# An eight-layer sequence model on eight cores: first local-attention stack with query units packed across sequences, a tick of four quarters, and the softmax's sum divided out of the output

**Profile.** The page is one execution under the profiler, slowest core; times in us unless marked ns, Lnnn a source line. Parts: engine busy times, 40 slices in busy tenths (PEclk is TensorE's granted clock), DMA queues, the critical chain, the costliest instruction groups (busy, mean ns, idle before and its releaser), DMA issues. The chain is left out here.

```text
span 5069.7 us, 83035 instructions; the slowest of 8 cores (4932.8 to 5069.7 us)
## 1 busy us (share of the span) xinstructions
PE 3974.9 (78%) x30084; PEld 2320.4 (46%) x30084; DVE 2983.7 (59%) x4628; ACT 2421.4 (48%) x4964; POOL 2350.7 (46%) x2277
## 2 busy tenths in 40 slices
PE   5587777868998559858687798797887878688777
PEld 2122223322332237533476576574665657455455
DVE  5888862468885654354564564664636556266643
ACT  4556552146664136510465565564655555322655
POOL 0699960007772126503464464562735546132633
PEclk7678897875556668767677777786777878677877
DMA  1000000000000000030122122121221212100000
GB/s 38 0 0 1 0 3 19 9 3 1 0 0 5 0 19 1 7 127 17 64 80 91 36 74 87 44 85 60 83 84 55 75 62 65 57 3 1 23 19 3
DMA packets 88087, 178.16 MB, mean 35 GB/s; under 512 B 17767, under 2 KB 34351, under 8 KB 85506
## 3 DMA queue, kind: packets, MB, share of 16 engines
q1 hardware_dynamic: 86722, 169.71, 10.3%
q0 software_dynamic: 960, 3.15, 0.2%
HBM read 122.47 MB, written 50.33 MB: 34 GB/s over the span
## 5 line engine op out<-in xcount | busy, mean ns | idle before, releaser
L462 PE MATMUL L_attn_Y<-L_attn_hC,ident 128*128 128x512 f32 x768 | 585.8, 865 | 70.3 <-POOL L_attn_hC L552 69.1
L3066 POOL TENSOR_TENSOR L_ffn_l_t<-L_ffn_l_t 128x512 f32<-128x512 f32 x328 | 424.4, 1294 | 168.5 <-DVE L_ffn_l_t L3098 168.5
L2859 PE MATMUL L_ffn_l_A<-L_ffn_w_high,L_ffn_h_high 128*128 128x512 f32 x496 | 278.3, 561 | 139.8 <-DVE L_ffn_l_t L3098 74.8
L3072 POOL TENSOR_TENSOR L_ffn_l_t<-L_ffn_l_t,L_ffn_l_rn 128x512 f32<-128x512 f32 x328 | 342.5, 1044 | 49.0 <-POOL L_ffn_l_rn L3068 0.9
L486 ACT ACTIVATE L_attn_dA<-L_attn_dt,L_attn_A 128x512 f32<-128x512 f32 x384 | 265.2, 691 | 206.1 <-DVE L_attn_h L630 201.6
L545 POOL TENSOR_TENSOR L_attn_dBx<-L_attn_dtx,L_attn_BS 128x512 f32<-128x512 f32 x256 | 321.3, 1280 | 0.1
L462 PEld LDWEIGHTS L_attn_Y<-L_attn_hC,ident 128*128 128x128 f32 x768 | 155.0, 246 | 310.5 <-issue 155.0
L3124 DVE TENSOR_TENSOR x_window<-x_window,L_ffn_l_A 128x128 f32<-128x128 f32 (+3 forms) x80 | 21.6, 270 | 448.6 <-PE L_ffn_l_A L2936 448.6
L2880 PE MATMUL L_ffn_l_T<-ident,L_ffn_l_t 128*128 128x128 f32 x1312 | 239.4, 314 | 50.5 <-POOL L_ffn_l_t L3072 47.8
L630 DVE TENSOR_TENSOR_SCAN L_attn_h<-L_attn_dA,L_attn_h,L_attn_dBx 128x512 f32<-128x512 f32 x192 | 241.6, 1278 | 46.4 <-ACT L_attn_dA L486 24.4
L630 DVE TENSOR_TENSOR_SCAN L_attn_h<-L_attn_dA,L_attn_dBx 128x512 f32<-128x512 f32 x192 | 232.7, 1219 | 58.5 <-issue 30.8
(11 more groups left out here) (441 smaller groups left out, 10365.6 us busy)
## 6 DMA issues: line engine op xcount, KB each, us to landing
L_ffn_l_vs<-L_ffn_vd SPq DMA_DIRECT2D x552, 128.0 KB
L_ffn_vd<-L_ffn_l_vn SPq DMA_DIRECT2D x64, 512.0 KB, 2.9
w_L_ffn_wqkv<-in_L_ffn_wqkv SPq DMA_DIRECT2D x6, 1536.0 KB, 6.5
w_L_ffn_wo<-in_L_ffn_wo SPq DMA_DIRECT2D x6, 512.0 KB, 7.0
w_L_ffn_tabs<-in_L_ffn_tabs SPq DMA_DIRECT2D x6, 512.0 KB, 8.0
w_L_ffn_w<-in_L_ffn_w SPq DMA_DIRECT2D x8, 384.0 KB, 3.1
L_ffn_vd<-L_ffn_l_vn SPq DMA_DIRECT2D x8, 384.0 KB, 3.0
x<-in_xT SPq DMA_DIRECT2D x1, 2048.0 KB, 9.1
```

Of the source, the lines that this page charges most:

```text
L462: nc.tensor.matmul(Y[o][:, half(s)], chip.ident[:, :], hC[:, k % HC, :], start=state(s) == 0, stop=state(s) == NS - 1).then_inc(Y_ps, 1)
L2859: mm = nc.tensor.matmul(out, h[:, b, tokens], w[:, columns], start=i == 0, stop=i == 2)
L3066: nc.gpsimd.tensor_tensor(here, here, t2[:, g % 2, :, :, :], ALU.add).then_inc(sum_in, 1)
L3072: nc.gpsimd.tensor_tensor(flat, flat, rn[:, g % GRING, :].unsqueeze(2).broadcast_to([P, GH, HD]), ALU.mult).then_inc(final_in, 1)
```

**Timings so far.**

- time, median of 3: 5008.27 us (4982.88 to 5062.92)
- profiled execution, slowest core (6): 5069.7 us
- profiled execution, cores 0 to 3: 4932.8 to 4955.4 us, mean granted TensorE clock 0.80
- profiled execution, cores 4 to 7: 5048.4 to 5069.7 us, mean granted clock 0.73
- busy on core 6, whole span: PE 78%, DVE 59%, ACT 48%, POOL 46%
- stack `L2_ffn` on core 6: from about 2,420 to 4,370 us of the span

**Reference program.**

```python
DIM, DEPTH, HEADS, DIM_HEAD, WINDOW = 128, 6, 16, 64, 32; INNER = 1024
def attn_layer(x, Wqkv, qs, ksc, Wo):          # x: 4 x 1024 x 128, tokens shifted by one in half the features
    q, k, v = heads(split(x @ Wqkv, 3))
    q, k = l2norm(q) * qs, l2norm(k) * ksc
    q = q * cos * scale + rotate_half(q) * sin * scale
    k = k * cos / scale + rotate_half(k) * sin / scale
    # each block of 32 queries sees its own block and the one before it
    sim = where(i < j or i > j + 32 or before the start, -max, einsum(q, k) * 8)
    return heads_joined(softmax(sim) @ v) @ Wo
for i in range(DEPTH):
    x = attn_layer(shift_tokens(x), Wqkv[i], q_scale[i], k_scale[i], Wo[i]) + x
    x = ffn_layer(shift_tokens(x), ln_g[i], ln_b[i], W1[i], b1[i], W2[i], b2[i]) + x
```

**Modification.** Queries and keys of the four sequences lie one behind the other in groups of 32, and units of four groups are cut from that row of groups, over the borders of sequences; a unit of queries that spans two is first copied together by GpSimd (`join`). With n groups of queries in each sequence there are then n units of queries and n + 1 of keys. Rotary tables and masks are laid out by the host for each pattern of a unit. The tick has four quarters, one projection group in each, with the other work of all engines given places among them; `A` has four banks instead of two, and the mix writes into the banks of the scores, whose own two are gone. The two small ScalarE steps of the inverse norm take two groups at once. The weights stay unnormalized: VectorE multiplies the mixed output by the reciprocal while it takes it out of PSUM, where ScalarE had copied it. The output projection comes one tick later, and the next layer's `wqkv` is loaded during attention.

```diff
+def patterns(n_groups):
+
+    return n_groups // math.gcd(n_groups, PER_UNIT)
...
+    NQ, NK = groups_of(n_q, window)
+    Q_PATTERNS, K_PATTERNS = patterns(NQ), patterns(NK)
+    NU, LAG, AHEAD, VRING, TRING, KRING, QRING = NQ, 4, 2, 2, 5, 4, TOK // P // PAIRS
+    CUT = NK * G
+    used = slice(WIN - CUT, WIN)
...
+    def groups_in(n):
+        return [(s, s // NQ, s % NQ) for s in range(n * PER_UNIT, (n + 1) * PER_UNIT)]
...
+    key_of = lambda s: s + s // NQ
...
+        for u in ((0, 1) if n == 0 else (n + 1,)):
+            groups += [(True, u, part) for part in range(PARTS)]
+        groups += [(False, n, part) for part in range(PARTS)]
         last_group.append(len(groups))
...
+    NG, FIRST = len(groups), last_group[0]
+    slots_at = lambda n: list(range(FIRST)) if n == -AHEAD else list(range(FIRST + PER_UNIT * (n + AHEAD - 1), FIRST + PER_UNIT * (n + AHEAD)))
+    ticks = range(-AHEAD, NU + AHEAD)
+    exists = lambda n: 0 <= n < NU
+    values_at = lambda n: n + AHEAD if n + AHEAD <= NU else None
...
-        A, T, S, O = [[psum(ctx, nc, f"{tag}_{n}{i}", [P, CH]) for i in range(2)] for n in "ATSO"]
...
+        A = [psum(ctx, nc, f"{tag}_A{i}", [P, CH]) for i in range(4)]
+        T, S = [[psum(ctx, nc, f"{tag}_{n}{i}", [P, CH]) for i in range(2)] for n in "TS"]
...
             def project(g):
-                b, of_k, start, _, _, part, _ = groups[g]
+                of_k, u, part = groups[g]
                 first = INNER * of_k + part * CH
-                pe.wait_ge(h_low_in, b + 1)
+                if of_k:
+                    pe.wait_ge(h_low_in, (PER_UNIT * u + PER_UNIT - 1) // NK + 1)
+                    high, low = h_high[:, u * P:(u + 1) * P], h_low[:, u * P:(u + 1) * P]
+                elif u in split_units:
+                    k = split_units.index(u)
+                    pe.wait_ge(joined_in, 4 * (k + 1))
...
                 free_A(("g", g))
-                product(A[place_A["g", g] % 2][:, :], b, start, slice(first, first + CH)).then_inc(proj_ps, 1)
...
-                b, start, ng = unit(n)
...
+                need(pe, o_in, 2 * (n - 1))
...
-                    for g in range(ng):
-                        k0 = start + g * G - window - k_first
+                    for g, (s, _, _) in enumerate(groups_in(n)):
+                        k0 = key_of(s) % (KRING * PER_UNIT) * G
+                        ways = [(0, k0, KEYS)] if k0 + KEYS <= KRING * P else [(0, k0, G), (G, 0, KEYS - G)]
                         for r in range(2):
...
             def turn_weights(n):
-                pe.wait_ge(norm_in, n + 1)
+                pe.wait_ge(exp_in, n + 1)
...
             def mix(n):
                 pe.wait_ge(pt_in, 2 * (n + 1))
-                pe.wait_ge(v_spread, spread_after[n + 1])
+                pe.wait_ge(v_spread, 16 * 2 * PER_UNIT * (n + 1))
+                pe.wait_ge(less_in, 2 * min(n + 2, NU))
                 need(pe, o_in, 2 * n)
...
-                            mm = nc.tensor.matmul(O[r][g * G:(g + 1) * G, h * HD:(h + 1) * HD],
+                            mm = nc.tensor.matmul(S[r][g * G:(g + 1) * G, h * HD:(h + 1) * HD],
...
-            def project_out(n):
...
+            def project_out(n, i):
+                pe.wait_ge(ot_in, 2 * n + i + 1)
+                if i == 0:
+                    free_A(("o", n))
+                for h in range(i * HALF_PAIRS, (i + 1) * HALF_PAIRS):
...
+            for n in ticks:
+                for k, g in enumerate(slots_at(n)):
+                    if g < NG:
+                        project(g)
+                    if k == 0 and exists(n):
+                        scores(n)
+                    if 0 <= g - LAG < NG:
                         turn_group(g - LAG)
-                    if k == 1 and n >= 1:
+                    if k in (0, 1) and exists(n - 2):
+                        project_out(n - 2, k)
+                    if k == 1 and exists(n - 1):
+                        turn_weights(n - 1)
+                    if k in (2, 3) and values_at(n) is not None:
+                        values(values_at(n), k - 2)
+                    if k == 2 and exists(n - 1):
                         mix(n - 1)
-                if n + AHEAD == NU - 1:
-                    for g in range(len(groups) - LAG, len(groups)):
-                        turn_group(g)
-                if n >= 1:
-                    if n + AHEAD >= NU:
-                        mix(n - 1)
-                    turn_outputs(n - 1)
-                for u in values_at(n + 1):
-                    for part in range(PARTS):
-                        values(u, part)
-                if n >= 1:
-                    project_out(n - 1)
+                    if k == 3 and exists(n - 1):
+                        turn_outputs(n - 1)
...
+            def inverse_norms(j):
+                act.wait_ge(ssq_in, 2 * j + 2)
+                need(act, final_in, 2 * j - 2)
+                here = rn[:, j % 2, :, :]
+                nc.scalar.activation(here, ssq[:, j % 2, :, :], ACT.Ln, scale=2.0 ** 30, bias=chip.eps[:, 2:3]).then_inc(ln_in, 1)
+                act.wait_ge(ln_in, j + 1)
+                nc.scalar.activation(here, here, ACT.Exp, scale=-0.5, bias=chip.eps[:, 3:4]).then_inc(rn_in, 1)
...
-            def outputs(n):
-                act.wait_ge(av_ps, n + 1)
-                need(act, ot_ps, 2 * n)
-                for r in range(2):
-                    nc.scalar.activation(o[0:rows(n), :, r, :], by_head(O[r], n), ACT.Copy).then_inc(o_in, 1)
...
+            def scale(g):
                 pool.wait_ge(sum_in, g + 1)
-                pool.wait_ge(cap_in, g + 1)
-                flat = here.rearrange("p h a c -> p h (a c)")
-                nc.gpsimd.tensor_tensor(flat, flat, rn[:, g % GRING, :].unsqueeze(2).broadcast_to([P, GH, HD]), ALU.mult).then_inc(final_in, 1)
-
-            def share(n):
-                here = p[0:rows(n), n % 2, :, :, :]
-                by = rec[0:rows(n), n % 2, :, :].unsqueeze(3).broadcast_to([rows(n), PAIRS, 2, KEYS])
-                pool.wait_ge(rec_in, n + 1)
-                nc.gpsimd.tensor_tensor(here, here, by, ALU.mult).then_inc(norm_in, 1)
...
+            def join(k):
+                n = split_units[k]
+                pool.wait_ge(h_low_in, pieces(n)[-1][0] + 1)
+                for b, _, size, to in pieces(n):
+                    at = (key_of(PER_UNIT * n + to // G) + 1) * G
+                    nc.gpsimd.tensor_copy(x_high[:, k, to:to + size], h_high[:, at:at + size]).then_inc(joined_in, 1)
+                    nc.gpsimd.tensor_copy(x_low[:, k, to:to + size], h_low[:, at:at + size]).then_inc(joined_in, 1)
+
...
-            def less_maximum(n):
...
+            def less_maximum(n):
                 need(dve, pt_ps, 2 * (n - 1))
...
+            def outputs(n):
+                dve.wait_ge(av_ps, n + 1)
+                dve.wait_ge(rec_in, n + 1)
+                need(dve, ot_ps, 2 * n)
+                for r in range(2):
+                    by = rec[:, n % 2, :, r].unsqueeze(2).broadcast_to([P, PAIRS, HD])
+                    nc.vector.tensor_tensor(o[:, :, r, :], by_head(S[r]), by, ALU.mult).then_inc(o_in, 1)
...
+            for n in ticks:
+                for k, g in enumerate(slots_at(n)):
+                    if k == 2 and exists(n - 2):
+                        add_out(n - 2)
+                    if k == 3 and exists(n - 1):
+                        outputs(n - 1)
...
-                    rotate(g)
+                    if g < NG:
+                        rotate(g)
...
-                    if k == 1 and n >= 0:
+                    if k == 0 and exists(n):
+                        maximum(n)
+                    if k == 1 and exists(n):
+                        less_maximum(n)
+                    if k == 3 and exists(n):
                         total(n)
...
-            def ffn_loads(sp):
+            def attention_loads(sp):
                 for n in ffn_names:
                     sp.dma_start(t[n][:], dram[n][l]).then_inc(ffn_in, 16)
-
-            grouped_attention(chip, f"{tag}_l{l}", t, heads, window, n_out + 1, a_sems, 3 + l, ffn_loads)
+                if l + 1 < depth:
+                    sp.dma_start(t["wqkv"][:], dram["wqkv"][l + 1]).then_inc(wqkv_in, 16)
```

More of the change, by code:

```diff
@@ L2411, in local_mlp @@
         wqkv, w_high, w_low = t["wqkv"], t["w_high"], t["w_low"]
-        chunks = [slice(n, n + CH) for n in range(0, wqkv.shape[1], CH)] if w_loaded else []
+        chunks = [slice(n, n + CH) for n in range(0, wqkv.shape[1], CH)] if tabs_loaded else []
         chunk_at = {len(items) - len(chunks) + k: k for k in range(len(chunks))}
@@ L2730, in groups_of, with packed_attention @@
     n_groups = -(-n_q // G)
[L2731 to L2737, removed]
+    return n_groups, n_groups + window // G
+def patterns(n_groups):
+    return n_groups // math.gcd(n_groups, PER_UNIT)
+def packed_attention(chip, tag, t, heads, window, n_q, sems, first_mask, loads):
     nc = chip.nc
@@ new lines, in packed_attention, with pieces @@
```

(147 more changed lines are left out.)

292 lines of the change are left out of this document (139 added, 153 removed).

**Effect.** Change in run time: -8.3%.

| | before | after |
|---|---|---|
| time, median of 4 | 5002.64 us (4982.88 to 5062.92) | 4573.92 us (4556.79 to 4688.48) |
| ratio, 95% interval | | 0.9168 (0.9114 to 0.9223) |
| profiled execution, slowest core | 5069.7 us | 4576.8 us |
| core 1 of it | 4947.2 us | 4542.1 us |
| six attentions, core 1 | 1648 us | 1220 us |

A forecast was written before the change was run, and what follows sets the result against it. TensorE was taken to bound the attention tick on core 6, with waits between engines mattering as much on core 1. From 5008 us, 140 us of TensorE work and 78 us of waits come off: 4790 us, range 4700 to 4890.

The forecast's parts named there:

- Less work: Six attentions: query units 80 to 69, key and value units 84 to 75; about 140 us less TensorE work.
- Waits: Six attentions: four banks, quarters and GpSimd without the weights take 75 to 80 us off 238 us of TensorE waits.
- TensorE being busy 18 of 20 us on the slowest core: Steady attention on core 6: TensorE bounds the tick; on core 1, busy 33 of 40 us, waits matter as much.
- Banks: Six attentions: four banks attack TensorE's 75 us of waits for a free bank A; no separate saving given.
- The softmax's sum: Six attentions: GpSimd without the weights attacks TensorE's 48 us of waits for GpSimd's result; no separate saving given.
- VectorE's load: Each attention unit: two added VectorE passes, about 0.68 us, 94 us in all; busy 14 or 15 of 20 us.
- the other side: Attention ticks: the ring or VectorE's order stretches them to 23.5 us, giving 5030 us; slower had 0.03.
- The feared ring through the shared score banks: Attentions: scores, maximum, exponent, mix and VectorE's scaling must close each tick; at 23.5 us, 69 ticks take 1620 us.

**Why the prediction was too small.**

The prediction said 4790 us, from 140 us less work of TensorE and 78 us less waiting, in a range of 4700 to 4890. The kernel took 4574. The direction and the place were right: all of the gain lies in the six attentions, 1648 to 1220 us on core 1.

**Less work: right.** Eleven units of queries and nine of keys and values less were put at 140 us. With the packing alone the kernel took 4862 us, 141 less than 5003; by the ratio the packing is worth 105 to 183 us, so the closeness is in part luck. TensorE's busy time in the attentions fell by 162 us, with the mean granted clock a little higher, 0.87 for 0.84.

**Waits: the step that failed.** Of 238 us in which TensorE waited for a bank, for GpSimd or ahead of the output turns, 75 to 80 were expected to go, for banks, quarters and the softmax together. On core 1, where these waits were 277 us, 203 went and 74 are left. In time, everything beyond the packing was worth 288 us, 4862 to 4574 (272 by the ratios). The main cause is the order of the tick in quarters, with the four banks that it can use: with packing, four banks and the scaling by VectorE, but the four projection groups in one go, the kernel took 4895 us; the quarters took 321 us off that. (That step has with it norms two at a time, one more group in flight and the output projection a tick later; these were not tried apart.) In the old order the burst of four groups asks GpSimd for 4.7 of 5 us while TensorE starves, and scores and mix then fill TensorE while GpSimd has 0.2 of 5. So TensorE waited 116 us for GpSimd and 156 us ahead of the output turns, and in quarters 35 and 17. TensorE being busy 18 of 20 us on the slowest core had been read as its being the bound; its busy share was an average over two regimes in neither of which all engines worked. The Trainium skill, "Perfetto Trace Analysis", Optimization Strategy, says of kernels with several regimes that "performance may be improved by interleaving those regimes"; the kernel without the quarters agrees, at 321 us more.

**The clock: left out of the sum.** Only waits and work were priced. From the kernel without the quarters to the changed one TensorE has about the same instructions (4653 and 4652 in the first attention), yet its busy time fell from 1170 to 1034 us as the mean granted clock in the attentions rose from 0.84 to 0.93; idle time fell by 184 us besides. In the old order the clock goes down in the part of most ticks in which TensorE starves. So in the second attention of the kernel before, core 1, where it reaches 0.50, its lower level of 1.2 GHz:

```profile
2951.00:2956.00 5.00, 2.43 (x15) 1.41 (x13) 4.96 (x9) 4.29 (x12) 4.70 (x7) 0.96 0.38 112
2956.00:2961.00 5.00, 4.57 (x17) 3.88 (x17) 1.02 (x2) 2.02 (x5) 4.85 (x5) 0.50 0.00 0
2961.00:2966.00 5.00, 5.00 (x142) 4.02 (x142) 0.19 (x1) 0.00 (x0) 0.13 (x1) 0.52 0.37 134
2966.00:2971.00 5.00, 4.64 (x145) 3.97 (x146) 4.95 (x9) 4.28 (x9) 1.91 (x3) 1.00 0.64 185
```

In the steady part of the changed kernel it stays at 1.00, 2.4 GHz, in each of twelve windows of 5 us. The Trainium skill, "TensorE: Matmul & The Clock Gate", HAM oscillation, tells of waits between bursts of matmuls that send TensorE back to the lower clock each time; the trace agrees in part, as some ticks of the old order stay at 1.00. It is not the sum of idle time that counts: with two banks in the new order TensorE idled 330 us, about as before the change, and the clock stayed at 0.92. Nor does the mean clock account for all of the busy time: in the third attention it was 0.91 before and after, and busy time still fell from 204 to 182 us. How much of the 136 us is on the path was not measured apart.

**Banks: right in kind, wrong in place.** Four banks were expected to take waits away by themselves. In the old order they did nothing (ratio 1.0047, 0.9975 to 1.0118), since waits for GpSimd rose from 66 to 120 us; in the quarters, two instead of four cost 4746 - 4574 = 172 us. The order gave something without them: with two banks the kernel with quarters and VectorE's scaling took 4746 us, 116 less than with the packing alone. How much of the 116 is VectorE's emptying of the mix's bank was not tried apart.

**The softmax's sum: GpSimd was not it.** Taking the weights off GpSimd was expected to help. With GpSimd normalizing them again and VectorE copying the output, the kernel took 4572 us, the changed kernel's own time. With ScalarE copying it, it was 1.2% slower: TensorE then waits 67 us instead of 17 for the copy, ahead of the output turns. Whether GpSimd's pass would cost something in the old order, where GpSimd is full in its burst, was not tried.

**VectorE's load, and the other side: the work as said, the share not, and no threat.** VectorE's two passes took 684 ns each, 0.68 us as forecast. It was to be busy 14 or 15 of 20 us; in the steady part it is busy 52.7 of 60, 17.6 of 20, as the tick got shorter. The feared ring through the shared score banks, 23.5 us a tick, did not bind: a tick takes 14.7 us. It had been 17.5 us on that core, where the prediction took 19.3 from windows of 20 and 40 us with 324 instructions a unit, and for this rival about 20 (80 ticks in 1600 us; at 19.3 they are 1544).

**What to carry to other kernels.**

When one tick holds a part that several engines feed (projections through VectorE and GpSimd) and a part that is TensorE's alone, look at windows shorter than a tick: if an engine is full in one and idle in the next, spreading the work over the tick can gain more than the waits shown, as the clock can come with it. Add PSUM banks together with the order that can use them, and test each half alone: here the banks alone gave nothing and the order with VectorE's scaling 116 us. Give the copy that TensorE waits for to an engine whose program has nothing ahead of it that waits itself; how idle that engine is does not tell, as ScalarE had sat idle for 2.82 us up to the instruction two ahead of its copy, and still began it 1.9 us after the mix.

**What was not expected of the hardware.**

TensorE's clock went down inside a tick. In the kernel with the four groups in one go TensorE worked 3.60 and 2.66 of two windows of 5 us; the granted clock was 1.00 in the first, 0.73 in the second, and 0.92 in the next. But the kernel before, in its third attention, had two windows in a row that look much the same and kept 1.00:

```profile
3245.00:3250.00 5.00, 3.05 (x14) 1.70 (x14) 4.96 (x11) 3.90 (x12) 4.70 (x6) 1.00 0.11 28
3250.00:3255.00 5.00, 3.38 (x20) 2.55 (x21) 2.52 (x5) 2.94 (x7) 4.85 (x6) 1.00 0.00 0
```

And 330 us of idle time cut into short waits (two banks, new order) left the mean at 0.92. A matmul takes longer in the kernel with the lower clock: the second product of 128 x 512 took 465 ns in the mean before and 428 after. What sets the one case apart from the other was not measured.
